# Scatters in runs of eight, and an iota operand in PSUM, in a four-layer graph network kernel

### Which function is being tuned?

```python
def _L3_gnn_ref(x, edge_index):
    from_, to_ = (edge_index[0], edge_index[1])
    deg = jax.ops.segment_sum(jnp.ones_like(to_, dtype=x.dtype), to_, num_segments=n)
    deg_inv = jnp.where(deg > 0, 1.0 / jnp.sqrt(deg), 0.0)
    norm = deg_inv[from_] * deg_inv[to_]
    m_j = norm[:, None] * x[from_]
    out = jax.ops.segment_sum(m_j, to_, num_segments=n)
    return out
...
x = _layernorm(x + _L0_gnn_ref(...)); x = _layernorm(x + _L1_gnn_ref(...))
x = _layernorm(x + _L2_gnn_ref(...)); x = _layernorm(x + _L3_gnn_ref(x, edge_index))
```

### What does the change do?

A new constant for the scatters by source alone: they go in runs of eight, of which seven are counted and waited for. Ahead of the last stage VectorE copies the iota (128x128) to PSUM bank 2, which the stage does not use otherwise, and the one-hots are compared with that copy. Elsewhere nothing changes.

```diff
 RUN = 4
+RUN_S = 8
...
             for c in range(EC):
-                j = int(c % RUN == RUN - 1)
+                j = int(c % RUN_S == RUN_S - 1)
                 if c == FIRST:
                     pool.wait_ge(row_set.sem, rows_s_set)
                     pool.nop(nofuse=True)
-                if c and c % RUN == 0:
+                if c and c % RUN_S == 0:
                     pool.wait_ge(scattered[0].sem, scattered[0].n)
...
         n3 = TILES["d"] // W
+        iota3 = bank[2][:, 0:P]
+        step(dve.tensor_copy(iota3, node_iota[:]))
...
                     dve.tensor_tensor(
-                        ohs[b][:], node_iota[:].unsqueeze(1).broadcast_to([P, W, P]),
+                        ohs[b][:], iota3.unsqueeze(1).broadcast_to([P, W, P]),
                         key["d"][:, bass.ds(i * W, W)].unsqueeze(2).broadcast_to([P, W, P]), ALU.is_equal).then_inc(oh_set.sem, 1)
```

### What does the profiler show before the change?

One profiled execution on the slowest core, in us unless ns is written; L12 is line 12 of the kernel. 1 busy time (PEld: TensorE's weight loads), 2 busy tenths in 40 slices (PEclk: granted clock), 3 DMA queues, 4 the chain that ended last, 5 costly groups with the idle time before them and its releaser, 6 DMA issues. The chain is left out here.

```text
span 11690.6 us, 188727 instructions
## 1 busy us (share of the span) xinstructions
PE 8503.0 (73%) x45085; PEld 7080.9 (61%) x45086; DVE 5778.8 (49%) x14751; ACT 2481.0 (21%) x4616; POOL 7539.9 (64%) x7547
## 2 busy tenths in 40 slices
PE   4676188867887777777777778999996668873333
PEld 2665044446675666666666667888885557763333
DVE  9775000024443444344434446888888744443223
ACT  0000033421111111111111114555554711110000
POOL 5555677767775777577757773555553557776776
PEclk5555599977777777777777778999998978885555
DMA  1333144441113111311121116888886412221111
GB/s 30 92 108 100 34 144 143 137 99 52 51 52 73 52 51 52 73 52 52 51 64 51 52 47 184 253 254 254 253 254 163 142 48 63 62 59 23 25 25 26
DMA packets 854763, 1110.05 MB, mean 95 GB/s; under 512 B 337332, under 2 KB 531545, under 8 KB 853399
## 3 DMA queue, kind: packets, MB, share of 16 engines
q1 hardware_dynamic: 306058, 473.67, 14.2%
q0 software_dynamic: 264160, 418.34, 12.9%
q10 hardware_dynamic: 284332, 215.58, 7.1%
HBM read 898.41 MB, written 208.50 MB: 95 GB/s over the span
## 5 line engine op out<-in xcount | busy, mean ns | idle before, releaser
L1206 POOL DMA_INDIRECT gx_l<-xr,gi_l x4160 | 4023.0, 967 | 1691.2 <-issue 857.6
L1315 DVE TENSOR_TENSOR aggT_l<-aggT_l,psum 64x128 f32 x4160 | 1158.0, 278 | 850.7 <-DVE aggT_l L1315 721.7
L1886 POOL DMA_INDIRECT gx<-xr,gi x832 | 900.7, 1083 | 968.2 <-DVEq L1975 421.0
L1898 PE MATMUL psum<-cw,xa 128*128 128x256 f32 x6656 | 1505.2, 381 | 23.4 <-DVE xa L1984 18.1
L1328 DVE TENSOR_TENSOR pre_s_l<-psum,gx_l 128x512 f32<-128x512 f32 x520 | 359.7, 692 | 2157.6 <-DMA gx_l<-xr,gi_l 2153.9
L1898 PEld LDWEIGHTS psum<-cw,xa 128*128 128x128 f32 x6656 | 1235.3, 190 | 231.6 <-issue 76.4
L1371 PE MATMUL psum<-ptab,oht 128*128 x6656 | 1149.9, 345 | 294.4 <-issue 229.9
L1371 PEld LDWEIGHTS psum<-ptab,oht 128*128 128x128 f32 x6656 | 1088.8, 256 | 393.5 <-issue 392.3
L926 POOL DMA_INDIRECT slots_s<-rec_s,row_s x806 | 805.5, 999 | 594.9 <-issue 339.4
L2508 POOL DMA_INDIRECT gx_l<-xr,gi_l x832 | 823.0, 989 | 321.0 <-issue 155.6
L1955 ACT COPY xT<-psum 32x512 f32<-32x512 f32 x1664 | 955.8, 574 | 286.7 <-PE psum L1923 269.6
(11 more groups left out here) (374 smaller groups left out, 12201.3 us busy)
## 6 DMA issues: line engine op xcount, KB each, us to landing
wkv<-slots_d ACTq DMA_DIRECT2D x208, 568.0 KB, 6.7
kr<-keyrow_s SPq DMA_DIRECT2D x416, 256.0 KB
shb<-shT SPq DMA_DIRECT2D x1664, 64.0 KB
gx_l<-xr,gi_l POOLq DMA_INDIRECT x4992, 2.4
vtab<-kv ACTq DMA_DIRECT2D x208, 256.0 KB
v_in<-vtab SPq DMA_DIRECT2D x104, 512.0 KB, 3.5
hT<-noderow SPq DMA_DIRECT2D x101, 512.0 KB
kr<-keyrow_d SPq DMA_DIRECT2D x208, 128.0 KB
```

The costliest lines, as they stand in the source:

```text
L1206: pool.indirect_dma_start(gx[j][:, c_, :], None, xr, bass.IndirectOffsetOnAxis(ap=gi[j][:, c_:c_ + 1], axis=0)).then_inc(rows_in[j][h].sem ...
L1315: ins = dve.tensor_tensor(a, a, sums(j, h), ALU.add)
L1886: pool.indirect_dma_start(gx2[r][:, t, :], None, xr2, bass.IndirectOffsetOnAxis(ap=gi1[j][:, t:t + 1], axis=0)).then_inc(rows_in1[r][h].se ...
L1898: ins = pe.matmul(bank[2 + p][:, t % 2 * OKV:(t % 2 + 1) * OKV], xa[j][:, c, t * P:(t + 1) * P], cw[:, c, :], start=c == 0, stop=c == KC - 1)
```

### How fast was the old version?

| | us |
|---|---|
| median of three runs | 11738.46 (11718.89 to 11747.63) |
| the profiled execution | 11692.45 |
| its span | 11690.6 |
| GpSimd busy | 7539.9 (64%) |
| VectorE busy | 5778.8 (49%) |
| TensorE matmuls busy | 8503.0 (73%) |
| 806 scatters by source (L926) | 805.5 busy, 594.9 idle before them |
| 832 gathers of the last stage (L2508) | 823.0 busy, 321.0 idle before them |

### What did the forecast say?

GpSimd was taken to set the pace in both places. Savings of 115 us (scatters by source) and 34 us (last stage) sum to 149, less a little: 11738 - 138 = 11600 us, 8 in 10 between 11565 and 11690.

### Faster or slower?

The edit saved 1.7% of the run time.

The changed kernel takes 11519.4 us (median of 4 runs, 11518.0 to 11522.1), the kernel before 11728.7 us (4 runs, 11710.0 to 11747.6): ratio 0.9825, 95% interval 0.9814 to 0.9837. It is 209 us faster; 11600 us (138 us less) was forecast, in a range from 11565 us. The direction and the two places were forecast rightly, the size was not.

The account below looks back on a forecast made before the run.

Parts of the forecast that it names:

- the two places: The scatters by source and the last stage, in both of which GpSimd was taken to set the pace.
- GpSimd alone sets the end of the sort: Scatters by source: only GpSimd keeps back the scatters by destination, so whatever is saved moves everything behind it.
- if the gap stays what it is, eight scatters take 12.4 us: Scatters by source, 350 to 1075 us: unchanged wait per run, 12.4 us where eight took 14.6; 115 us less.
- the time before 350 us: Scatters by source up to 350 us: no saving was counted there.
- one stretched gather in eight: Last stage: the gather beside the SBUF comparison loses its stretch with the iota in PSUM, 104 x 0.33 = 34 us.
- The hesitation in the sum: Taken off the 149 us for a gap growing with more scatters under way, leaving 138 us.
- The way to the other side: Busy scatters by source: slow small-row writes double waits or worse, loads slow, comparison still holds GpSimd: 11760 us; slower 0.03.

### Why was the prediction right in direction and wrong in size?

The forecast was 138 us less, the measurement 209 us less.

That GpSimd alone sets the end of the sort, and that all that is saved there moves the rest forward, was right. The scatters by destination began 170 us earlier, right behind the last scatter by source, and runs of eight by themselves, without the iota in PSUM, made the kernel 162 us faster (11508.8 against 11670.6 us).

The step that failed is "if the gap stays what it is, eight scatters take 12.4 us": the gap was taken for the latency of one scatter beside busy DMA engines, to be paid once per wait, and the term came to 115 us. Measured were 170 us. Eight scatters took 11.4 us in the mean. By themselves they take 10.6 us, so a wait cost 0.8 us and not about 2. (The forecast also put the time before 350 us at nothing; six more scatters had gone by then, 184 against 178.) The gap was no property of the scatter. It was the rest of a turn of another loop: VectorE works out the places by destination in turns of 7.3 us, and each turn loads 768 KB in a burst; the scatter that GpSimd waited for landed only when the burst had passed. Four scatters, 5.5 us by themselves, were thereby held to one run per turn, 7.3 us, in the whole stretch from 350 to 1075 us. With the two loads cut from 128 partitions to one and the runs of four kept, the period was 5.6 us and 510 scatters went in that stretch instead of 400, though VectorE's turn stayed at 7.3 us. And where GpSimd issued a scatter every 1.32 us, whatever the loads did, only 134 of the 4979 packets of its scatters that fell beside a 512 KB load fell into the first three fifths of it. With runs of five the period stayed at 7.3 us, with runs of ten it was 14.6 us, two turns, and the kernel with ten reached the end of the scatters at 1244.7 us, later than eight in any of four profiled executions (1229.3 to 1238.7). Eight is faster than forecast because 10.6 us lies between one turn and two: holding it to two would take a wait of 4 us more than its own, and only 5 of its 61 runs there were held so long (14.0 to 15.3 us).

The Trainium skill, page "DMA: Bandwidth & Descriptors", section "Queues, rings and completion order", says that each DMA engine takes its queue rows in turn, a packet at a time, and drains a packet of typically about 9 to 17 descriptors before it switches. The 512 KB load has 128 rows of 4 KB in the trace, 8 for each of the 16 engines if they are spread evenly, which by that figure (an estimate) may be a single packet. The trace is in line with this: from 895.25 to 896.75 us it has 103 rows of the load and no small write. How the descriptors were packed, no run here shows.

The hesitation in the sum, 11 us taken off "for a gap that grows with more scatters under way", went the wrong way. No such growth was seen: a rolling window with at most four under way, waiting for a pair issued two pairs earlier, was faster than runs of eight (end of the scatters at 1211 us against 1232), and one with six under way was faster still (1165 us).

The last stage was right: forecast 34 us less, by one stretched gather in eight; measured 37 us in the trace, and 32 us (11638.8 against 11670.6 us) with the iota in PSUM and the runs of four kept. The comparison took 1.22 us before and after. The gather beside it went from 1.32 to 0.94 us, and no gather of the stage took over 0.96 us. The evidence in the trace of before was that gathers beside the additions, which read one operand from PSUM, were not stretched. The Trainium skill, page "SBUF — State Buffer", section "SBUF: two separate sides", says that VectorE and GpSimd share a pair of SBUF ports as an exclusive lock, that a VectorE operation with two SBUF inputs takes it against a GpSimd operation that reads SBUF, and that whichever starts first keeps it for the whole instruction. For a gather that begins inside the comparison the trace of before agrees: the 99 gathers of the stage that took over 1 us all ended 0.81 to 0.83 us after the comparison did. The other way round it does not: 95 comparisons began with 0.3 us or more of a gather still to run and took 1.22 to 1.23 us, as the others did.

The way to the other side that I named, in which eight scatters wait twice as long because the queue is slow with small rows, did not come about: without the bursts, the same 8-byte rows left 8.6 us of waits for landing in 725 us. The range began at 11565 us, and no case in it had the gap nearly vanish. The trace of before had what was needed for one: the period of a run of four and the period of VectorE's loop are both 7.3 us, and the forecast uses neither.

### What carries over to other kernels?

When an engine's waits have a steady length, compare the period of its pattern with the periods of the other loops that run beside it; if they agree, the wait is what the other loop leaves, and changing the number of items per wait works by steps, not in proportion (a run of four and a run of five took the same 7.3 us, and a scatter cost 1.46 us in runs of ten against 1.42 in runs of eight). Better than a longer run is a window that rolls: with the iota in PSUM kept, waiting for the pair three back left no wait beyond the usual 0.30 us (ratio to the kernel before 0.9764), and doing so at every place that had the same limit made the kernel 3.7% faster than the one before. A VectorE operation that stretches a neighbouring GpSimd transfer can be mended by moving one operand to PSUM, but it is worth doing where GpSimd sets the pace and that operation is the one that disturbs: in the last stage it gave 37 us, in the layers no gain was seen, as 501 of the 524 stretched gathers there began beside another operation.

### What did the runs show of the hardware?

- Two engines that waited for no semaphore of each other's in that stretch ran in step through the DMA engines: the period of a run of ten scatters was 14.61 us in the mean, twice the 7.3 us of the other loop, for the whole of 700 us.
- Small writes waited behind the rows of a large load on another queue: of 4979 packets of 4 to 64 bytes beside 98 loads of 512 KB, 134 fell into the first three fifths of a load. A scatter that met such a load let its waiter go on about 4.6 us after its start, against 2.9 us in the quiet stretch.
- Indirect writes of 128 rows of 8 bytes, issued every 1.32 us in the mean, showed no limit of their own: with a window of six, 548 of them went in 725 us beside 111 GB/s of other traffic, with 0.305 us between them.
- A gather that starts during VectorE's comparison of two SBUF operands ends 0.81 to 0.83 us after the comparison, however early in it it began: 1.32 us for one that began 0.72 us into it, up to 1.86 us. One that started 0.53 us before the comparison did takes its usual 0.94 us, and the comparison beside it is not longer. With one operand in PSUM neither is stretched, and the comparison is not slower (1.22 us).
- In the layers the transposed one-hots, one tensor in SBUF compared with a value per partition, do the same: with the window of six, 501 of the 524 gathers there that took over 1 us began during them, and ended 0.80 to 0.85 us after them.
